# Value products ahead of the channel's run, and the channel receptance as two products

**Trace summary.** One profiled execution on the slowest core, in us unless ns is written; L12 is line 12 of the kernel. 1 busy time (PEld: TensorE's weight loads), 2 busy tenths in 40 slices (PEclk: granted clock), 3 DMA queues, 4 the chain that ended last, 5 costly groups with the idle time before them and its releaser, 6 DMA issues.

```text
span 1827.4 us, 26251 instructions
## 1 busy us (share of the span) xinstructions
PE 1535.6 (84%) x8996; PEld 730.3 (40%) x8996; DVE 1221.1 (67%) x1929; ACT 1141.1 (62%) x2020; POOL 161.5 (9%) x116
## 2 busy tenths in 40 slices
PE   3889988798799995689988879779998679787978
PEld 1333333355455541233333326445554235432543
DVE  7899996586655425699999568665542649544853
ACT  4767776456577766377777636566777547534653
POOL 0000000273000000000000037200000003000300
PEclk8999999999899997799999999989999889988998
DMA  4000000000000002000000000000000100100000
GB/s 162 1 19 0 19 1 0 1 2 2 1 1 1 1 1 107 33 1 19 2 17 1 1 1 2 1 1 1 1 1 1 47 23 3 47 24 0 2 1 24
DMA packets 7906, 26.19 MB, mean 14 GB/s; under 512 B 864, under 2 KB 1120, under 8 KB 7136
## 3 DMA queue, kind: packets, MB, share of 16 engines
q1 hardware_dynamic: 7776, 24.48, 3.7%
HBM read 19.23 MB, written 4.19 MB: 13 GB/s over the span
## 4 chain that ended last, share of the span: by engine, by line
PE 55%; DVE 16%; issue 16%; ACT 9%; POOL 3%; DMA 0%; DVEq 0%; ACTq 0%; POOLq 0%; SPq 0%
PE banks_lower L439 7%; PE banks_upper L1155 7%; PE banks_upper L302 4%; PE banks_upper L439 4%; PE banks_upper L1002 3%; DVE b_m L587 2%; PE banks_upper L808 2%; PE banks_lower L795 2%; ACT b_rs L320 2%; PE banks_lower L1576 2%; PE banks_upper L1004 2%; PE banks_lower L1173 2%; PE banks_lower L1584 2%; PE banks_lower L1002 1%; PE banks_lower L297 1%
## 5 line engine op out<-in xcount | busy, mean ns | idle before, releaser
L439 PE MATMUL banks_lower<-b_m,layer_weights 128*128 128x512 f32 x512 | 259.8, 637 | 76.2 <-DVE b_m L587 58.7
L1237 ACT ACTIVATE b_vs<-banks_upper 128x512 f32<-128x512 f32 x256 | 139.5, 600 | 111.9 <-PE banks_upper L1004 111.6
L439 PEld LDWEIGHTS banks_lower<-b_m,layer_weights 128*128 128x128 f32 x512 | 95.8, 196 | 217.9 <-DVE b_m L587 94.7
L302 PE MATMUL banks_upper<-b_sq,wts 128*128 128x512 f32 x272 | 142.8, 653 | 26.9 <-ACT b_sq L312 23.3
L1155 PE MATMUL banks_upper<-b_vs,b_m 128*64 128x512 f32 x512 | 139.2, 618 | 4.7 <-issue 4.2
L317 ACT ACTIVATE b_rs<-banks_upper,wts 128x512 f32<-128x512 f32 x128 | 86.2, 691 | 40.7 <-PE banks_upper L302 40.2
L587 DVE SCALAR_TENSOR_TENSOR b_m<-b_sq,layer_weights,b_hp 128x512 f32<-128x512 f32 x160 | 109.9, 744 | 0.0
L307 ACT ACTIVATE b_sq<-banks_lower 128x512 f32<-128x512 f32 x88 | 51.7, 595 | 79.1 <-PE banks_lower L297 60.7
L297 PE MATMUL banks_lower<-x,wts 128*128 128x512 f32 x112 | 65.2, 713 | 42.1 <-DVE x L1501 29.1
L904 POOL TENSOR_TENSOR b_m<-b_m,b_sq 128x512 f32<-128x512 f32 x8 | 9.9, 1280 | 993.0 <-DVE b_sq L939 993.0
L302 PEld LDWEIGHTS banks_upper<-b_sq,wts 128*128 128x128 f32 x272 | 49.5, 204 | 114.4 <-ACT b_sq L307 56.4
(11 more groups left out here) (317 smaller groups left out, 3488.9 us busy)
## 6 DMA issues: line engine op xcount, KB each, us to landing
layer_weights<-layer_w SPq DMA_DIRECT2D x8, 836.5 KB, 5.6
context<-ctxT SPq DMA_DIRECT2D x4, 1024.0 KB, 6.8
wts<-w SPq DMA_DIRECT2D x1, 2308.0 KB, 13.8
x_in<-xT SPq DMA_DIRECT2D x8, 256.0 KB, 6.2
outT<-x SPq DMA_DIRECT2D x8, 256.0 KB, 2.3
kept<-x_in SPq DMA_DIRECT2D x4, 256.0 KB, 2.1
residual<-x SPq DMA_DIRECT2D x4, 256.0 KB, 2.1
b_kp<-x SPq DMA_DIRECT2D x4, 256.0 KB, 2.6
```

The lines of the kernel that those rows point to most:

```text
L302: nc.tensor.matmul(B(g), W("mean"), flat("sq", g), start=True, stop=True).then_inc(var_done, 1)
L439: return nc.tensor.matmul(out, lwt[l % 2][:, LW[name]:LW[name] + P], rhs, start=start, stop=stop)
L1237: nc.scalar.activation(h_(n), banks[4 + n % 3][:, :], ACT.Gelu).then_inc(gelu_done, 1)
```

**Timings so far.**

- median of three runs: 1835.12 us (1830.13 to 1842.4)
- profiled execution: 1829.25 us, span 1827.4 us, mean granted TensorE clock 0.937
- TensorE (PE) busy: 1535.6 us, 84%
- VectorE (DVE) busy: 1221.1 us, 67%
- ScalarE (ACT) busy: 1141.1 us, 62%
- GpSimd (POOL) busy: 161.5 us, 9%

**Reference program.**

```python
for l in range(n_layer):
    h = layer_norm(x, ln1_w[l])
    prev = time_shift(h)
    k = jnp.einsum('btc,oc->bto', h * tm_mix_k[l] + prev * (1 - tm_mix_k[l]), tm_k_w[l])
    v = jnp.einsum('btc,oc->bto', h * tm_mix_v[l] + prev * (1 - tm_mix_v[l]), tm_v_w[l])
    r = jax.nn.sigmoid(jnp.einsum('btc,oc->bto', h * tm_mix_r[l] + prev * (1 - tm_mix_r[l]), tm_r_w[l]))
    wkv = wkv_scan(k, v, time_decay[l], time_first[l])
    x = x + jnp.einsum('btc,oc->bto', r * wkv, tm_o_w[l])
    h = layer_norm(x, ln2_w[l])
    prev = time_shift(h)
    kk = jnp.einsum('btc,fc->btf', h * cm_mix_k[l] + prev * (1 - cm_mix_k[l]), cm_k_w[l])
    vv = jnp.einsum('btf,of->bto', jnp.square(jax.nn.relu(kk)), cm_v_w[l])
    rr = jax.nn.sigmoid(jnp.einsum('btc,oc->bto', h * cm_mix_r[l] + prev * (1 - cm_mix_r[l]), cm_r_w[l]))
    x = x + rr * vv
```

**Change tried.** The value mix and the value products of the time mixing go ahead of the channel's norm and first up products. The channel receptance is no longer a product of a mixed input: its weights are scaled once per layer on VectorE by the mixing vector (`cr_now`) and subtracted from themselves (what stays in `cr`), and the product becomes two that add up in PSUM, one of the normed input and one of its shift. `cr_now` lies in the buffer of the context, whose load now waits for the last recurrent layer. The product that centres the output weights moves behind the first up products and into a bank A, and its copy on ScalarE behind the first relu. Declarations of semaphores are left out of the diff.

```diff
@@ -150,6 +150,7 @@
             dispatch_hi, dispatch_lo = part("dispatch_hi", 2 * CH), part("dispatch_lo", 2 * CH)
         xin = sb("x_in", HTOK)
         cx = sb("context", HTOK)
+        cr_now = [cx[:, k * P:(k + 1) * P] for k in range(2)]
         ssm_y = sb("ssm_y", HALVES * HTOK)
         per = {}
         for name in ["sq", "rs", "hp", "m0", "m1", "m2", "kp", "vs", "mx", "e1", "e2", "nu", "de", "E"]:
...
@@ -367,10 +368,11 @@
                 else:
                     sp.wait_ge(y_kept, i * G)
                     sp.dma_start(wts[:, RAW_AT:RAW_AT + RAW], w_dram[:, RAW_AT:RAW_AT + RAW]).then_inc(wts_loaded, 16)
-                sp.dma_start(cx[:, :], ctxT[:, i * HTOK:(i + 1) * HTOK]).then_inc(ctx_loaded, 16)
                 for k in range(2):
                     sp.wait_ge(x_ready, ev(i, f"cm{k}", G - 1))
                     sp.dma_start(lwt[k][:, :], lw_dram[:, (k + 2) * LCOLS:(k + 3) * LCOLS]).then_inc(lw_loaded[k], 16)
+                sp.wait_ge(x_ready, ev(i, f"cm{LAYERS - 1}", G - 1))
+                sp.dma_start(cx[:, :], ctxT[:, i * HTOK:(i + 1) * HTOK]).then_inc(ctx_loaded, 16)
 
                 if i == 0:
                     for g in range(G):
...
@@ -414,6 +416,9 @@
         def per_hidden(i, l, g, j):
             return i * (LAYERS * G * HJ) + (l * G * HJ + (g // 2) * (2 * HJ) + j * 2 + g % 2 + 1)
 
+        def set_at(i, l, step):
+            return i * (3 * LAYERS) + 3 * l + step
+
         def per_square(i, l, g, j):
             last = HJ - 1
             return i * (LAYERS * G * last) + (l * G * last + (g // 2) * (2 * last) + j * 2 + g % 2 + 1)
...
@@ -472,18 +477,19 @@
             for g in times:
                 pe.wait_ge(k_mixed, per_layer(i, tl, g))
                 mm(A(g), tl, "tk", flat("m0", g)).then_inc(keys, 1)
-            if times == (0, 1):
-                mm(B(0)[:, 0:P], tl, "to", W("center")).then_inc(w_product, 1)
+            for g in times:
+                pe.wait_ge(v_mixed, per_layer(i, tl, g))
+                mm(B(g), tl, "tv", flat("m1", g)).then_inc(values, 1)
             up(0)
             if times == (0, 1):
-                pe.wait_ge(w_centered, weights_at(i, tl))
-            for g in times:
-                pe.wait_ge(v_mixed, per_layer(i, tl, g))
-                mm(B(g), tl, "tv", flat("m1", g)).then_inc(values, 1)
+                pe.wait_ge(k_copied, per_layer(i, tl, 0))
+                mm(A(0)[:, 0:P], tl, "to", W("center")).then_inc(w_product, 1)
             up(1)
             down(0)
             up(2)
             down(1)
+            if times == (0, 1):
+                pe.wait_ge(w_centered, weights_at(i, tl))
             for g in times:
                 pe.wait_ge(r_mixed, per_layer(i, tl, g))
                 pe.wait_ge(k_copied, per_layer(i, tl, g))
...
@@ -491,9 +497,10 @@
             up(3)
             down(2)
             for g in channels:
-                pe.wait_ge(cr_mixed, per_layer(i, cl, g))
+                pe.wait_ge(layer_set, set_at(i, cl, 3))
                 pe.wait_ge(relud, per_hidden(i, cl, g, HJ - 1))
-                mm(A(g), cl, "cr", flat("m1", g)).then_inc(recept2, 1)
+                nc.tensor.matmul(A(g), cr_now[cl % 2], seqs("hp", g), start=True, stop=False)
+                mm(A(g), cl, "cr", seqs("hp", g, 1), start=False).then_inc(recept2, 1)
             down(3)
             for g in times:
                 pe.wait_ge(r_gate, per_layer(i, tl, g))
...
@@ -543,11 +550,11 @@
                 nc.scalar.activation(c_bias[:, 0:1], B(0)[:, 2 * P:2 * P + 1], ACT.Copy).then_inc(w_centered, 1)
                 act.wait_ge(w_product, weights_at(i, LAYERS + 1))
                 nc.scalar.activation(W("f_w2"), B(1), ACT.Copy).then_inc(w_centered, 1)
+            relu(0)
             if times == (0, 1):
                 act.wait_ge(w_product, weights_at(i, tl))
-                nc.scalar.activation(lwt[tl % 2][:, LW["to"]:LW["to"] + P], B(0)[:, 0:P],
+                nc.scalar.activation(lwt[tl % 2][:, LW["to"]:LW["to"] + P], A(0)[:, 0:P],
                                      ACT.Copy).then_inc(w_centered, 1)
-            relu(0)
             square(0)
             relu(1)
             for g in times:
...
@@ -602,8 +609,12 @@
             if times == (0, 1):
                 decay = wexp[:, tl % 2:tl % 2 + 1]
                 dve.wait_ge(decay_exp, i * LAYERS + (tl + 1))
+                cr = lwt[tl % 2][:, LW["cr"]:LW["cr"] + P]
+                nc.vector.tensor_scalar(cr_now[tl % 2], cr, par(tl, "cmix_r"), None, ALU.mult).then_inc(layer_set, 1)
                 nc.vector.tensor_scalar(wdec[tl % 2][:, :], W("pad_reset"), decay, None,
-                                        ALU.subtract).then_inc(wdec_done, 1)
+                                        ALU.subtract).then_inc(layer_set, 1)
+                dve.wait_ge(layer_set, set_at(i, tl, 1))
+                nc.vector.tensor_tensor(cr, cr, cr_now[tl % 2], ALU.subtract).then_inc(layer_set, 1)
                 nc.vector.tensor_tensor(wbonus[:, tl % 2:tl % 2 + 1], par(tl, "first"), decay,
                                         ALU.subtract).then_inc(bonus_decay, 1)
 
...
@@ -621,12 +632,12 @@
                 norm_vector(dve, i, f"tm{tl}", par(tl, "ln1"), times)
                 diff(dve, i, f"tm{tl}", times)
                 mix_time(dve, i, tl, times, "mix_k", "m0", k_mixed)
+                mix_time(dve, i, tl, times, "mix_v", "m1", v_mixed)
             norm_vector(dve, i, f"cm{cl}", par(cl, "ln2"), channels)
             diff(dve, i, f"cm{cl}", channels)
             mix_channel("cmix_k", "m0", ck_mixed)
-            mix_time(dve, i, tl, times, "mix_v", "m1", v_mixed)
             if times:
-                dve.wait_ge(wdec_done, i * LAYERS + (tl + 1))
+                dve.wait_ge(layer_set, set_at(i, tl, 2))
             for g in times:
                 dve.wait_ge(k_copied, per_layer(i, tl, g))
                 nc.vector.tensor_tensor_scan(padded("mx", g), wdec[tl % 2][:, :], padded("kp", g), NEG,
...
@@ -643,7 +654,6 @@
                 nc.vector.tensor_scalar(seqs("e1", g), by_seq(flat("E", g)), 0.0, None, ALU.max).then_inc(e1_arg, 1)
                 nc.vector.tensor_scalar(flat("E", g), flat("E", g), wbonus[:, tl % 2:tl % 2 + 1], CLAMP,
                                         ALU.add, ALU.min).then_inc(bonus_arg, 1)
-            mix_channel("cmix_r", "m1", cr_mixed)
             mix_time(dve, i, tl, times, "mix_r", "m2", r_mixed)
             for g in times:
                 dve.wait_ge(values, per_layer(i, tl, g))
...
@@ -693,6 +703,7 @@
             norm_vector(dve, i, f"tm{tn}", par(tn, "ln1"), coming)
             diff(dve, i, f"tm{tn}", coming)
             mix_time(dve, i, tn, coming, "mix_k", "m0", k_mixed)
+            mix_time(dve, i, tn, coming, "mix_v", "m1", v_mixed)
 
         def ev_seqs(g):
             return seqs("vs", g)
```

More of the change, by code:

```diff
@@ L211, in program @@
         normed, diffed = sem("normed"), sem("diffed")
-        decay_exp, wdec_done = sem("decay_exp"), sem("wdec_done")
+        decay_exp, layer_set = sem("decay_exp"), sem("layer_set")
         k_mixed, v_mixed, r_mixed = sem("k_mixed"), sem("v_mixed"), sem("r_mixed")
@@ L223, in program @@
         log_done, inv_done, opened, gated = map(sem, ["log_done", "inv_done", "opened", "gated"])
-        ck_mixed, cr_mixed, hidden, relud, sq_done, ffn_out, recept2, rr_gate, cm_prod = map(
-            sem, ["ck_mixed", "cr_mixed", "hidden", "relud", "sq_done", "ffn_out", "recept2",
+        ck_mixed, hidden, relud, sq_done, ffn_out, recept2, rr_gate, cm_prod = map(
+            sem, ["ck_mixed", "hidden", "relud", "sq_done", "ffn_out", "recept2",
                   "rr_gate", "cm_prod"])
@@ L474, in rwkv_tensor @@
                 mm(A(g), tl, "tk", flat("m0", g)).then_inc(keys, 1)
-            if times == (0, 1):
-                mm(B(0)[:, 0:P], tl, "to", W("center")).then_inc(w_product, 1)
-            up(0)
-            if times == (0, 1):
-                pe.wait_ge(w_centered, weights_at(i, tl))
             for g in times:
@@ L482, in rwkv_tensor @@
                 mm(B(g), tl, "tv", flat("m1", g)).then_inc(values, 1)
+            up(0)
+            if times == (0, 1):
+                pe.wait_ge(k_copied, per_layer(i, tl, 0))
+                mm(A(0)[:, 0:P], tl, "to", W("center")).then_inc(w_product, 1)
             up(1)
```

**Predicted.** VectorE looked like the bound, but the engines take turns and TensorE's products delay the slot's final combination. 1835 us plus 13 (7 full slots, 3 scaling, 3 channel-only slots), less a little, gave 1846 us, range 1826 to 1862.

**After the run.** New time over old: 1.0033, so close to no change.

The changed kernel takes 1838.49 us (median of 20 runs, 1832.01 to 1844.45) against 1832.88 us for the kernel before (20 runs, 1827.57 to 1842.4). The ratio is 1.0033, with a 95% interval of 1.0020 to 1.0046: slower by 5.6 us, where 11 had been forecast.

A forecast was written before the change was run, and what follows sets the result against it.

The forecast's parts named there:

- VectorE's saving turns into waiting: End of each full slot: the 1.37 us of receptance mix taken off VectorE only makes it idle longer before the combination.
- Scaling of the weights, 3 us: Scaling the receptance weights on VectorE: about 0.35 us, 8 times, adding 3 us.
- The last slot of each half, 1.7 us each: The two channel-only slots take the added receptance products' 1.7 us of TensorE whole, adding 3 us.
- The later load of the context hides: The context load, issued later, has two norms to hide behind; no time added for it.
- 0.5 us per full slot, 7 us in all: Slot end: receptance products start at most 0.4 us earlier, last 3.4 not 1.7 us; combination 0.5 us later, 14 slots.
- "A little less" for the earlier values: Value products moved into TensorE's idle time: an unsized small deduction for slots in which the earlier values help.

**Why the forecast had the direction right and the size too large.**

**The main cause.** The change made the kernel slower, by a ratio of 1.0033 (1.0020 to 1.0046), because it added work to TensorE at a place of the slot where TensorE sets the time. The two extra receptance products, 1.72 us, lie behind the last relu and ahead of the last down products, and VectorE can't combine the two results before both are there. With one of the two products per chunk left out and all else as changed, the ratio fell to 0.9866 (0.9844 to 0.9888), and every slot became 1.65 to 1.72 us shorter, the whole length of what was taken away. The receptance alone, with the values left in their old place, gave 1.0097; the values moved alone gave 0.9937. The measured 1.0033 is one set against the other: 0.97% - 0.63% = 0.34%. In the slots that run at full clock before the change (35.02 us) the receptance alone costs 0.78 us, the earlier values give 0.48, and the two together come to 35.27 us on average.

**VectorE's saving turns into waiting: right for the larger part.** The forecast was that the mix taken off VectorE, 1.37 us per slot, would be idled away later. VectorE is busy for 33.4 of the 35 us of a slot, which looks like the bound. Its wait for the down products went from 1.2 to 3.1 us in the slot that was read, and from 26.7 to 55.0 us in all. Putting the mix back, its output unused, made the slots 0.54 to 0.62 us longer, less than half of 1.37. What loses the saving are the added products: with one of the two per chunk left out, the slots average 33.58 us, against 34.54 where the values alone were moved and the mix stayed.

In "Perfetto Trace Analysis" of the Trainium skill, the section "Identifying the Most-Contended Engine" says to optimize first the engine with the highest occupancy. By that rule it is VectorE here. In this case the measurement is against taking it alone: VectorE lost 18.1 us of busy time over the program, and the time went up.

**Scaling of the weights, 3 us: right.** The two small operations once per layer cost 0.41 us, 3.3 us in all: without them the long slots are 35.33 instead of 35.74 us.

**The last slot of each half, 1.7 us each: right.** With channel mixing alone it went from 33.20 to 35.27 us, and in the second half from 33.19 to 35.03, 3.9 us in all against a forecast of 3.

**The later load of the context hides: right.** It is issued 1.3 us after the first half's last update of x, and its transfers end within 6 us of it. The first product that reads the context starts 27.5 us after that update, 25.9 before the change. The 1.6 us are not a wait for the load: the products ahead of it ran at a lower granted clock (0.91 over the first 20 us, against 1.00).

**0.5 us per full slot, 7 us in all: too large, and this is the step that failed.** The forecast let the receptance products start at most 0.4 us earlier, last 3.4 us instead of 1.7, and made the combination of both results, and with it the slot, 0.5 us longer. Two things were missing. The smaller one: it took the end of the product in front (less 0.4 us) as the start of the receptance, while a product behind another starts some 0.17 us before the other's end (in the changed kernel 182.45 against 180.74 + 1.88). The larger one: the lateness was carried as far as the combination and not on into the next slot. There VectorE idled 0.42 us before the norm that opens the time mixing, for the scale that ScalarE makes, in every second slot of the kernel before:

```profile
192.18 1.28 DVE L690 TENSOR_TENSOR b_m<-b_m 128x512 f32<-128x512 f32 x2
193.89 1.41 DVE L340 SCALAR_TENSOR_TENSOR b_hp<-banks_lower,layer_weights,b_rs 128x512 f32<-128x512 f32 x2 [0.42 <-ACT b_rs L320]
```

In the other slots the small operations that set up a layer fill this time, and the norm starts at the same point of the slot:

```profile
157.16 1.28 DVE L690 TENSOR_TENSOR b_m<-b_m 128x512 f32<-128x512 f32 x2
...
158.36 0.48 DVE L605 TENSOR_SCALAR wdec<-wts,wexp 128x520 f32<-128x520 f32 x1
158.76 0.15 DVE L607 TENSOR_TENSOR wbonus<-layer_weights,wexp 128x1 f32<-128x1 f32 x1
158.83 1.40 DVE L340 SCALAR_TENSOR_TENSOR b_hp<-banks_lower,layer_weights,b_rs 128x512 f32<-128x512 f32 x2
```

After the change the pair with the gap stands without it:

```profile
193.22 1.29 DVE L700 TENSOR_TENSOR b_m<-b_m 128x512 f32<-128x512 f32 x2
194.42 1.41 DVE L341 SCALAR_TENSOR_TENSOR b_hp<-banks_lower,layer_weights,b_rs 128x512 f32<-128x512 f32 x2
```

VectorE is late here, so the scale is there when it comes, and that gives back what the lateness cost. The down products that open the unbroken stretch of TensorE's list at the end of the slot, and wait for ScalarE's squares, show it: they started 22.87 us behind the update of x that opens the slot, and now start at 21.86 in the short slots, 1.0 us earlier and not 0.4 at most. The short slots, which have no setting up of a layer, went from an undisturbed 35.02 to 34.79 us: 0.23 shorter, where 0.5 longer was forecast. VectorE's account of such a slot is: 1.37 us of work, the 0.42 us wait and one of 0.39 us before the channel norm gone, against 1.81 us more before the combination (1.22 to 3.03) and a new 0.17 us between its two pieces, -0.20 in sum. The long ones, with it, went to 35.74: 0.72 longer, of which 0.41 are the scaling. The 0.31 that are left are near the forecast of 0.5, since these slots had no such wait to give back. Without the scaling the two kinds average (35.33 + 34.79) / 2 = 35.06 us, 0.04 over the undisturbed slot. So the term was worth about 0.5 us over 14 slots instead of 7. (These figures have the gain of the earlier values at the channel norm in them, as the forecast's 0.5 had.)

**"A little less" for the earlier values: not a little, and for a reason that was not seen.** In the kernel before, three of the six inner slots of each half had TensorE's granted clock at 0.95 on average, and were 0.5 to 0.75 us longer, 4 us in both halves. In these the granted clock was 0.57 to 0.69 over the first up products, mostly the 1.2 GHz level, behind 2.12 to 2.85 us in which TensorE had idled. The forecast rested on a slot without such a drop. The moved value products lie in that idle time, and all inner slots of the changed kernel ran at 1.00. Filling that idle time in the kernel before with products that nobody uses, and changing nothing else, brought all of them to 35.02 us and the program to 0.9979 (0.9966 to 0.9992) of its time. "TensorE: Matmul & The Clock Gate" of the Trainium skill says, under "What's actually happening", that the clock follows how busy TensorE has recently been, with 1.2 GHz when idle; the run with the idle time filled agrees, though some slots kept 1.00 behind 2.34 and 2.86 us of idle time.

**Together.** In the profiled executions, the inner slots come to 211.59 - 212.13 = -0.54 us per half, about -1.1 for both; the last slots +3.9; up to the first update of x of the first half +1.1. That is 3.9 us where 11 were forecast. So the inner slots, which were to cost most of it, became shorter on the whole, by what the clock gave back, and the forecast's direction holds in the recurrent layers by their first and last slots: in part luck. The two profiled executions are 11.4 us apart, the medians 5.6. The other 7.5 us of the profiled ones, 2.1 between the halves (the start of the second one's recurrent layers included) and 5.4 behind the second, lie almost wholly in stages that the change does not touch but for the context's load, with stretches at a granted clock of 0.66 that had 1.00 before. How much of this is in the medians isn't shown.

**What stays open.** What decides in which stretches the clock falls. In the kernel before, it fell in slots where TensorE had idled 2.12, 2.85 and 2.35 us before the first up product, and stayed at 1.00 in slots with 2.17, 2.17 and 2.34 us. With the receptance as two products and the values left in place, it stayed at 1.00 in five of the six slots with 2.86 us, and in the sixth, behind the same 2.86 us, the up products took 3.78 us instead of 1.98. Idle time at that place is one ingredient, as filling it showed, and its length alone does not decide.

**What to carry to other kernels.**

When work moves from one engine to another, look at where in the loop the receiving engine sets the time: 1.72 us of TensorE behind the last relu cost 1.7 us per slot, while the same amount put into an idle gap earlier in the slot gained time. Carry such a sum around the whole loop and not only to the join, since a wait later in the loop can absorb the lateness. And read the granted clock of every repetition before taking one of them as typical, and that of the unchanged stages before putting a difference down to the changed one.

**What the runs showed that was not expected.**

- Two unused products per slot, 1.7 us of added TensorE work, made the program 0.2% faster (ratio 0.9979, 0.9966 to 0.9992), because they kept the granted clock of the products behind them from falling: those took 1.98 us instead of 2.68 to 3.42.
- The clock's drops repeat: in the profiled execution of the kernel before, they fall in the same three inner slots in both halves, 724 us apart, with slot lengths within 0.05 us of each other (35.77, 35.51 and 35.77 us; 35.78, 35.48 and 35.77).
- The clock moved in stages whose code had not changed. With the receptance as two products and the values in their old place, the time from the last update of x of the first half to the first of the second was 484.07 us instead of 478.34; the granted clock was 0.91 instead of 1.00 over the first 20 us behind the last update of x, and 0.80 instead of 0.86 from 132 to 182 us behind it.
- From the last update of x of the second half to the end, the three profiled kernels with the receptance as one product of a mixed input (before, values first, gap filled) took 777.2 to 777.5 us, and the five others 780.1 to 783.9. It is one profiled execution of each, and the cause is open.
